# Identity transposes at the joints of stages, and a new order of setup and of the attention's first unit

**Profile.** How to read it: one execution, slowest core, us unless ns; L and a number is a source line. 1 busy time by engine, 2 the same in 40 slices (tenths; PEclk the granted TensorE clock), 3 DMA queues, 4 the chain that set the end, 5 groups by cost and what they waited for, 6 DMA issues and landing times. The chain is left out here.

```text
span 2504.1 us, 38311 instructions
## 1 busy us (share of the span) xinstructions
PE 2341.9 (94%) x13466; PEld 1944.9 (78%) x13466; DVE 1517.6 (61%) x2963; ACT 1203.0 (48%) x2535; POOL 873.7 (35%) x1024
## 2 busy tenths in 40 slices
PE   6898699999999988997999999999999999997999
PEld 4665367666776667886898988889898988986887
DVE  7566966777767775324666566666666566666421
ACT  2454566666666633223554545445454545443321
POOL 2321643554435510041535335253534435221000
PEclk8899999999999999998999999999999999998999
DMA  3122121111011113011010010101010010002200
GB/s 108 34 68 82 63 64 60 52 60 51 18 60 52 43 43 101 1 35 43 9 43 9 1 43 9 43 10 43 9 39 13 1 43 9 10 13 66 70 17 17
DMA packets 63537, 97.40 MB, mean 39 GB/s; under 512 B 6906, under 2 KB 35322, under 8 KB 61818
## 3 DMA queue, kind: packets, MB, share of 16 engines
q1 hardware_dynamic: 53562, 77.19, 9.4%
q10 hardware_dynamic: 9792, 17.83, 2.2%
HBM read 83.20 MB, written 15.99 MB: 40 GB/s over the span
## 5 line engine op out<-in xcount | busy, mean ns | idle before, releaser
L2278 POOL TENSOR_SCALAR a_prob<-a_prob,a_rec 128x768 f32<-128x768 f32 x256 | 232.8, 909 | 586.9 <-DVE a_rec L2548 586.9
L2442 ACT ACTIVATE a_ph<-psum 128x768 fp32r<-128x768 f32 x256 | 207.8, 812 | 431.1 <-PE psum L2319 431.1
L2553 DVE TENSOR_TENSOR a_pl<-psum,a_ph 128x768 fp32r<-128x768 f32 x256 | 244.9, 957 | 116.6 <-ACT a_ph L2442 116.2
L2542 DVE TENSOR_REDUCE a_nmax<-psum 128x1 f32<-128x768 f32 x256 | 244.3, 954 | 55.0 <-PE psum L87 53.8
L87 PE MATMUL psum<-a_ph,a_vh 128*128 128x256 f32 x768 | 234.4, 305 | 10.5 <-DVE a_ol L2559 9.6
L2435 ACT ACTIVATE a_prob<-psum,a_nmax 128x768 f32<-128x768 f32 x256 | 229.7, 897 | 17.7 <-DVE a_nmax L2542 17.5
L87 PE MATMUL psum<-a_ph,a_vl 128*128 128x256 f32 x768 | 216.8, 282 | 0.0
L87 PE MATMUL psum<-a_pl,a_vh 128*128 128x256 f32 x768 | 216.8, 282 | 0.0
L2319 PE MATMUL psum<-ident,a_prob 128*128 128x128 f32 x1536 | 211.0, 273 | 5.3 <-DVE a_pl L2553 2.8
L2319 PEld LDWEIGHTS psum<-ident,a_prob 128*128 128x128 f32 x1536 | 178.7, 140 | 22.9 <-issue 10.8
L87 PE MATMUL psum<-a_kh,a_qh 128*128 128x384 f32 x512 | 173.6, 339 | 1.4 <-DVE a_ql L2567 1.4
(11 more groups left out here) (301 smaller groups left out, 6382.5 us busy)
## 6 DMA issues: line engine op xcount, KB each, us to landing
a_raw<-in_group SPq DMA_DIRECT2D x8, 2048.0 KB, 9.4
a_raw<-in_group SPq DMA_DIRECT2D x8, 1536.0 KB, 7.6
g_wl<-dequantised SPq DMA_DIRECT2D x22, 512.0 KB, 3.5
dq_v<-in_nf ACTq DMA_DIRECT2D x35, 256.0 KB, 2.7
dequantised<-dq_turned ACTq DMA_DIRECT2D x33, 256.0 KB, 2.1
a_raw_o<-in_wo SPq DMA_DIRECT2D x16, 512.0 KB, 3.7
ix_raw<-in_idx_wq SPq DMA_DIRECT2D x16, 256.0 KB, 2.8
g_wl<-dequantised SPq DMA_DIRECT2D x44, 48.0 KB, 2.6
```

Source lines behind the costliest of these rows:

```text
L2278: nc.gpsimd.tensor_scalar(prob[:, v % 2, :], prob[:, v % 2, :], rec[:, v % 2:v % 2 + 1], 1.0, ALU.mult, ALU.mult).then_inc(normed, 1)
L2442: nc.scalar.activation(key_tiles(ph[:, (v // 2) % 2, :, (v % 2) * P:(v % 2 + 1) * P]), turned_banks, ACT.Copy).then_inc(pt_hi, 1)
L2542: nc.vector.tensor_reduce(nmax[:, s:s + 1], c.psum[:, 2 * s:2 * s + 2, 0:HK], mybir.AxisListType.XY, ALU.max, negate=True).then_inc(maxed, 1)
L2553: nc.vector.tensor_tensor(key_tiles(pl[:, m, :, cols]), turned_banks, f32(key_tiles(ph[:, m, :, cols])), ALU.subtract).then_inc(pt_lo, 1)
```

**Timings so far.**

| what | value |
|---|---|
| time, median of 3 runs | 2503.69 us (2503.57 to 2505.66) |
| the profiled execution: its own time, its span | 2506.03 us, 2504.1 us |
| busy share of the span: TensorE, VectorE, ScalarE, GpSimd | 94%, 61%, 48%, 35% |
| mean granted TensorE clock (1.00 is 2.4 GHz) | 0.979 |

**Reference program.**

```python
x = x + 0.5 * L0_ffn(layernorm(x))    # x W^T + bias + LoRA: "setup" merges W, then "ffn0"
x = x + L0_attn(layernorm(x))         # "latents", "indexer" + top-128 mask, "attention0" (32 heads, 8 groups)
x = x + 0.5 * L0_ffn(layernorm(x))    # "ffn0" again, with the merged W
x = x + 0.5 * L1_ffn(layernorm(x))    # "ffn1": silu(x dq1^T) * (x dq2^T) through dq3, weights quantised to NF4 and back
x = x + L1_attn(layernorm(x))         # "attention1": 32 heads, 8 key/value heads, keys from a cache
x = x + 0.5 * L1_ffn(layernorm(x))    # "ffn1" again
# L0_attn: scores = q_nope k_nope + q_pe k_pe; the indexer's top 128 keys of each query stay,
#          softmax, times v, times o_w
# nf4:     per block of 64, code[searchsorted(bounds, w / absmax)] * absmax
```

**Patch.** It adds `keep_warm`, which issues n transposes of the identity into a PSUM bank that nothing reads; it stands at the ends of setup, ffn0, latents, attention0, attention1 and the first ffn1, and between the first transposes of `z` in ffn0, ffn1, latents and attention1. Setup loads tiles 2 and 3 of X ahead of the weight, takes variance and first rows before the weight is added, and leaves the weight's low part (GpSimd) and the sums of tiles 4 to 7 (VectorE) to the first ffn0. In attention0 the first unit's maxima come before the fill planes and the low part of the output weight on VectorE, the wait for that low part stands behind the scores of unit 2 on TensorE, and planes are dealt out with other edges (four fill planes, not two, to ScalarE's early part).

```diff
+def keep_warm(c, pe, bank, n):
+    for _ in range(n):
+        pe.transpose(c.bank(bank)[:, 0:P], c.ident[:, :], c.ident[:, :])
...
 class Norm:   # vector()
+        if sums is None:
+            self.variance(dve, self.HALF, TT)
         for t in range(TT):
...
+            if sums is not None and t == 2:
+                sums(dve)
+                self.variance(dve, self.HALF, TT)
...
 # setup
+        def lows(pool):
+            for k in range(KT):
+                pool.wait_ge(w_hi, k + 1)
+                nc.gpsimd.tensor_tensor(wl[:, k, :], w_raw[:, k, :], f32(wh[:, k, :]), ALU.subtract).then_inc(w_lo, 1)
+        def second_half(dve):
+            for t in range(HALF, TT):
+                sums(dve, t)
...
                 two(0)
+                two(1)
                 sp.dma_start(w_raw[:, :, :], c.ins["w0"].rearrange("(k p) n -> p k n", p=P)).then_inc(w_loaded, 16)
...
+                for t in range(HALF):
+                    sums(dve, t)
+                norm.variance(dve, 0, HALF)
+                norm.begin(dve)
                 for k in range(KT):
                     add(k)
...
+                act.wait_ge(ident_made, 2)
+                nc.scalar.activation(norm.tmp[:, 1, HALF:TT], c.ident[:, HALF:TT], ACT.Sqrt)
+                norm.scalar_std(act, 0, HALF)
                 for k in range(KT):
                     act.wait_ge(summed, k + 1)
                     nc.scalar.activation(wh[:, k, :], w_raw[:, k, :], ACT.Copy).then_inc(w_hi, 1)
-                norm.scalar_std(act, 0, HALF)
...
+                pe.wait_ge(ident_made, 2)
+                keep_warm(c, pe, 7, 14)
...
 # ffn0 (both)
+                if rest is not None:
+                    rest.lows(pool)
                 job.gpsimd(pool)
...
+                    if rest is not None and t == 0:
+                        pe.wait_ge(rest.w_lo, KT)
...
                     norm.turn(pe, t)
+                    if t == 1:
+                        keep_warm(c, pe, 6, 4 if resumed else 8)
                     if t:
                         product_of(t - 1)
                 product_of(TT - 1)
+                keep_warm(c, pe, 6, 18)
...
 # ffn1 (both)
                 for t in range(6):
+                    if t in (2, 4, 5):
+                        keep_warm(c, pe, 6, 8 if t == 2 else 10)
                     norm.turn(pe, t)
...
+                if ahead:
+                    keep_warm(c, pe, 0, 20)
...
 # latents
+                    if t == 1:
+                        keep_warm(c, pe, 6, 6)
...
                 project(TT - 1)
+                keep_warm(c, pe, 6, 36)
                 for t in range(HALF, TT):
                     turn(t)
+                keep_warm(c, pe, 6, 16)
...
 # attention0
-        product_planes = lambda k: (range(0, 3) if k == 0 else range(2 * k + 1, 2 * k + 3)) if k < 7 else ()
+        product_edges = (0, 3, 6, 8, 10, 12, 13, 15)
+        product_planes = lambda k: range(product_edges[k], product_edges[k + 1]) if k < 7 else ()
...
-                    pe.wait_ge(wo_lo, g + 1)
                     for u in range(NU):
                         if u + 2 < NU:
                             scores(g, u + 2)
+                        if u == 0:
+                            pe.wait_ge(wo_lo, g + 1)
                         turn(g, u)
...
                 for t in range(TT):
                     output(NG0 - 1, t)
+                keep_warm(c, pe, 0, 36)
...
-                        beside.scalar_planes(act, g, product_planes(k) if k < 7 else fill_planes[:2])
+                        beside.scalar_planes(act, g, product_planes(k) if k < 7 else fill_planes[:4])
...
-                    beside.scalar_planes(act, g, fill_planes[2:])
+                    beside.scalar_planes(act, g, fill_planes[4:])
...
-                    beside.vector_planes(dve, g, fill_planes)
-                    dve.wait_ge(wo_hi, g + 1)
-                    nc.vector.tensor_tensor(wol[:, :, :].rearrange("p a n -> p (a n)"), c.banks(4, 2),
-                                            f32(woh[:, :, :]).rearrange("p a n -> p (a n)"), ALU.subtract).then_inc(wo_lo, 1)
...
                     maxes(0)
+                    beside.vector_planes(dve, g, fill_planes)
+                    dve.wait_ge(wo_hi, g + 1)
+                    nc.vector.tensor_tensor(wol[:, :, :].rearrange("p a n -> p (a n)"), c.banks(4, 2),
+                                            f32(woh[:, :, :]).rearrange("p a n -> p (a n)"), ALU.subtract).then_inc(wo_lo, 1)
                     maxes(1)
...
 # attention1
                     work(zero_g, item, n)
+                    if n == 0:
+                        keep_warm(c, pe, 6, 12)
+                keep_warm(c, pe, 6, 8)
                 scores(zero_g, 0, 0)
                 scores(zero_g, 0, 1)
                 for t in range(4, TT):
+                    if t == 6:
+                        keep_warm(c, pe, 6, 11)
                     norm.turn(pe, t)
+                keep_warm(c, pe, 6, 8)
...
                     output(t, c.bank(t % 4)).then_inc(work_done, 1)
+                keep_warm(c, pe, 6, 26)
```

More of the change, by code:

```diff
@@ L196, in rows, with vector @@
                                        ALU.subtract, ALU.mult).then_inc(self.z_ready, 1)
-    def vector(self, dve, after=lambda t: None):
-        self.variance(dve, self.HALF, TT)
+    def vector(self, dve, after=lambda t: None, sums=None):
+        if sums is None:
+            self.variance(dve, self.HALF, TT)
         for t in range(TT):
@@ L272, in setup, with sums @@
         x_loaded = [c.sem(f"su_x{i}") for i in range(HALF)]
+        def sums(dve, t):
+            dve.wait_ge(x_loaded[t // 2], 16)
+            norm.sums(dve, t)
+        def lows(pool):
[5 more added lines that the diff above has]
+                sums(dve, t)
         with nc.Block() as block:
@@ L285, in _ @@
                 two(0)
+                two(1)
                 sp.dma_start(w_raw[:, :, :], c.ins["w0"].rearrange("(k p) n -> p k n", p=P)).then_inc(w_loaded, 16)
-                for i in range(1, HALF):
+                for i in range(2, HALF):
                     two(i)
@@ L299, in _ @@
                 c.dequant.pool_tables(pool)
-                for k in range(KT):
-                    pool.wait_ge(w_hi, k + 1)
-                    nc.gpsimd.tensor_tensor(wl[:, k, :], w_raw[:, k, :], f32(wh[:, k, :]), ALU.subtract).then_inc(w_lo, 1)
             @block.vector
             def _(dve):
-                def sums(t):
-                    dve.wait_ge(x_loaded[t // 2], 16)
-                    norm.sums(dve, t)
                 def add(k):
@@ L315, in _ @@
                 dve.wait_ge(ident_made, 2)
-                c.dequant.vector_tables(dve)
+                half = Dequant.STEPS // 2
+                c.dequant.vector_tables(dve, range(half))
                 dve.wait_ge(lora, 48)
@@ L319, in _ @@
                                         ).then_inc(scaled, 1)
-                sums(0)
-                sums(1)
+                c.dequant.vector_tables(dve, range(half, Dequant.STEPS))
+                for t in range(HALF):
+                    sums(dve, t)
+                norm.variance(dve, 0, HALF)
+                norm.begin(dve)
                 for k in range(KT):
                     add(k)
[L324 to L330, removed]
             @block.scalar
             def _(act):
+                act.wait_ge(ident_made, 2)
+                nc.scalar.activation(norm.tmp[:, 1, HALF:TT], c.ident[:, HALF:TT], ACT.Sqrt)
+                norm.scalar_std(act, 0, HALF)
                 for k in range(KT):
@@ L343, in _, with __init__ @@
                     pe.matmul(c.bank(k), la[:, k * P:(k + 1) * P], lb[:, :], start=True, stop=True).then_inc(merged, 1)
+                pe.wait_ge(ident_made, 2)
+                keep_warm(c, pe, 7, 14)
+    return Rest(lows, second_half, w_lo, bias_loaded)
+class Rest:
+    def __init__(self, lows, sums, w_lo, bias_loaded):
+        self.lows, self.sums, self.w_lo, self.bias_loaded = lows, sums, w_lo, bias_loaded
 NF_SCALE = 2.0 ** 10
@@ L418, in pool_tables, with vector_tables @@
             self.c.nc.gpsimd.memset(self.sides[:, s:s + 1], self.side[s][1]).then_inc(made, 1)
-    def vector_tables(self, dve):
-        made = self.c.sem("dq_limbs")
-        for s in range(self.STEPS):
+    def vector_tables(self, dve, steps):
+        made = self.c.sem(f"dq_limbs{steps.start}")
+        for s in steps:
             for i, limb in enumerate((self.high[s], self.low[s])):
@@ L592, in tensor_turn, with ffn0 @@
         last.then_inc(dq.turned, 1)
-def ffn0(c, name, norm, wh, wl, following, beside, resumed=False):
+def ffn0(c, name, norm, wh, wl, following, beside, resumed=False, rest=None):
     nc = c.nc
@@ L660, in _ @@
                     norm.resume(dve)
-                norm.vector(dve, after)
+                if rest is not None:
+                    dve.wait_ge(rest.bias_loaded, 16)
+                norm.vector(dve, after, None if rest is None else rest.sums)
                 sums(TT - 3)
```

(4 more changed lines are left out.)

**Predicted.** The prediction took TensorE (94% busy) to bound the kernel. Its terms, 17 - 2 + 8 + 1 = 24 us saved, gave 2480 us, between 2465 and 2494, with chance 0.88 for faster.

**After the run.** The edit saved 0.57% of the run time.

| what | before | after |
|---|---|---|
| time, median of 4 runs | 2503.63 us (2503.37 to 2505.66) | 2490.7 us (2486.96 to 2491.15) |
| ratio | | 0.9943 (95% interval 0.9931 to 0.9955) |
| span of the profiled execution | 2504.1 us | 2489.1 us |
| mean granted clock in it | 0.979 | 0.993 |

The change takes 12.9 us off. The page after has these lines; the clock is at the upper level nearly everywhere in a view of 40 slices.

The account below looks back on a forecast made before the run.

Parts of the forecast that it names:

- term for attention0 (8 us): In attention0, earlier maxima and the moved wait take most of unit 2's 1.2 us waits in eight groups, planes more: 8 us.
- TensorE bounds the kernel, and its stretches at the lower clock hold the time: Whole kernel: TensorE 94% busy; time comes only from idle and lower-clock stretches, about 105 us at 1.2 GHz, nearly all at joints.
- 17 us from the clock: At seven joints of stages, transposes keep TensorE's clock up: 30 us at most, 17 us taken since VectorE paces the first transposes.
- less 2 for transposes that outlast their wait: At the joints, added transposes that run longer than the wait they fill give back about 2 us.
- the 36 at the end of attention0: At the joint to the second ffn0, 36 transposes make some 4.2 us inside the 5.83 us wait, adding little.
- 1 us from setup: Setup saves some 3 us ahead of its joint, but ffn0's first product waits for GpSimd's low parts, leaving 1 us.
- The other side, that transposes do not hold the clock up (2515 us): At the joints, some 300 transposes at the lower clock outlast waits by 20 us against 9 saved: 2515 us; slower had chance 0.05.

**Why the prediction was right on the whole, and half in its size.**

The forecast was 24 us less, in a range wide enough to lose the whole term for attention0 (8 us) and stay right; 12.9 us less were measured. The main cause of the 12.9 us is TensorE's clock at the four joints behind attention0. With the transposes at those joints alone, and all else as before, the kernel took 2495.0 us against 2505.9, 10.9 us less. With the new orders of setup and attention0 and no transposes at all it took 2504.4 against 2505.9, and the interval of that ratio (0.9981 to 1.0001) reaches no change.

- **TensorE bounds the kernel, and its stretches at the lower clock hold the time: right.** The stretches at 1.2 GHz shrank from some 105 us (clock 0.979) to some 35 us (0.993, so twice 0.7% of 2489 us), and the first products of the second ffn0 went from 0.63 to some 0.39 us each.
- **17 us from the clock, less 2 for transposes that outlast their wait: a little high as a sum, wrong by place.** Behind attention0 the joints gave 12.6 us in the trace. The joints in front of it gave 3.1 us by the latents, and the indexer gave it all back: the 16 transposes at the end of latents kept VectorE waiting 2.44 us at the stage's end, where it was 0.85 before, and further on the products of a head ran at 0.63 us. With those 16 left out, one run lost nothing there. Of the 15 us between the two profiled executions, 2.1 came in the top-k stretch, where nothing was changed; three kernels that were the same as the one before up to 900 us differed there by up to 1.4 us among themselves. I put it down to where the clock happened to fall, but that was not tested.
- **Which transposes hold the clock: not told apart in the prediction, which reckoned with the 36 at the end of attention0.** With only those at the ends of the late stages the kernel took 2504.6 us against 2509.1; with only those between the first operations of the late stages it took 2496.7 us. By the traces that is 3.5 and 7.7 us from nearly the same number of transposes: the fill of the long wait is the smaller part.
- **8 us from attention0: the step that failed.** The prediction took the wait of TensorE for ScalarE's exponentials, 1.2 us in eight groups, as time that earlier maxima would free. The wait went away, and in seven of the groups 1.4 us appeared ahead of the first transposes (0.3 us in the first group), 10.3 us in all where 9.4 had gone: these seven gained nothing, within 0.2 us, and the first some 0.6. The prediction read who released the wait, and not what came next in that unit. The transposes need the normalised rows, these the reciprocal, and the reciprocal stands in VectorE's queue behind the second unit's maxima and planes. Before, the planes in that queue ended at 461.98 us and the exponentials at 462.13; to bring the exponentials forward alone could free next to nothing. With the reciprocal moved ahead of the second unit's maxima the kernel took 2482.3 us, ratio 0.9909 in place of 0.9943, and seven groups came out 6.8 us shorter. Most of the 8 us was there, one instruction further on.
- **1 us from setup: right, within what one trace can tell.** TensorE began ffn0 3.7 us earlier, then waited 3.8 us for GpSimd's low parts, and the first product came 0.5 us earlier; in the traces of three other kernels with the same setup it came 0.7, 0.9 and 1.3 us earlier. In the timeline of the kernel after:

```profile
17.92 5.58 POOL L291 TENSOR_TENSOR f_wl<-su_w_raw,f_wh 128x512 fp32r<-128x512 f32 x4 [15.44 <-POOLq L297]
17.93 1.06 PE L254 MATMUL psum<-ident,z 128*128 128x128 f32 x8 [2.90 <-PEq L297]
23.64 0.76 PE L87 MATMUL psum<-f_wh,ZH 128*128 128x512 f32 x1 [3.77 <-POOL f_wl L291]
```

- **The other side, that transposes do not hold the clock up (2515 us): it did not come.** With nothing but identity transposes added, the stretches at the lower clock behind attention0 went, by the clock record of the two traces, from 51.2 us to one of 3.4 us. The Trainium skill, "TensorE: Matmul & The Clock Gate", Part 4 (PE-mode transpose), says that the upper clock does not engage for transpose-mode work. These traces do not agree with that, and the measurement decides.

**What to carry to other kernels.**

When an engine waits for A, look up what it needs right after A: if B ends at the same time, moving A forward moves the wait and no time; find the instruction that B ends with, and move that. In this kernel cheap work that holds TensorE's clock up was worth most directly ahead of the products, between the small operations that open a stage (7.7 us), and less in the long wait at the stage's end (3.5 us). Filler that outlasts the wait holds up the other engines at the stage's end: 16 transposes too many kept VectorE waiting 2.44 us there in place of 0.85.

**What the hardware showed that was not expected.**

Filling the long wait alone did not remove the slow stretch at the joint to the second ffn0. It made it shorter, 6.8 us in place of 10.2, and moved it: the clock fell at 909.9 us and not at 907.5, in a joint that lay 0.7 us earlier. What fell away had passed in idle time; as many products as before ran at 0.63 us each, from 912 to 916 us. A stretch at the lower clock costs by what lies in it, not by its length. At the indexer's first products, in the run without the 16 transposes, it cost 0.4 us at most, since VectorE, which takes up their result, was held by a transfer and the work behind it until then.

Identity transposes in fp32 took 0.114 us each at the upper clock (36 in 4.09 us), and with them in the waits the clock stayed up.
